# Adjacency weights kept in 4 by 4 quads of blocks instead of whole rows

## The edit

The 256 blocks of `v_sb` are placed otherwise. Each quad of 4 by 4 blocks is contiguous in a partition. In a quad above the diagonal the blocks lie row by row, in one below it column by column, and in one on the diagonal the first two rows lie by rows and the last two by columns. The copy in memory is put in the same order by the host. Where a tile's part was read as one run per block row (128 to 512 columns, 4 bytes each), it is now one run per partition, or one run per block column, where the rows and the columns of the tile allow it. The first tile takes three loads instead of two; all others take as many as before. Readers of `v_sb` take a block by `v_block`, or four blocks of a row by `v_row`, which below the diagonal and in the last two rows of a diagonal quad are 128-column runs with a stride. Branches for strips on GpSimd, which no step used, are dropped.

```diff
+def block_at(r, q):
+
+    i, j, a, b = chunk_of(r), chunk_of(q), r % G, q % G
+    if i < j or i == j and a < 2:
+        at = a * G + b
+    elif i > j:
+        at = b * G + a
+    else:
+        at = 2 * G + b * 2 + a - 2
+    return ((i * NC_ + j) * G * G + at) * P
+
+
+def block_step(r, c):
+
+    return block_at(r, c * G + 1) - block_at(r, c * G)
+
+
+def runs_of(first, end, c0, c1):
+
+    if block_step(first, c0 // CW) == P and block_step(end - 1, c0 // CW) == P:
+        return [(first, end, c0, c1)]
+    if first % G < 2 and block_step(first, c0 // CW) == P:
+        return [(first, 2, c0, c1)] + runs_of(2, end, c0, c1)
+    return [(first, end, at, at + P) for at in range(c0, c1, P)]
 
 
 PARTS = []
+LOADS = []
 _at = 0
 for _t in TILES:
     for _part in (row_part(*_t), col_part(*_t)):
-        _b0, _b1, _c0, _c1 = _part
-        if _b1 > _b0:
-            PARTS.append((_t, _part, _at))
-            _at += (_b1 - _b0) * P * (_c1 - _c0)
+        if _part[1] <= _part[0]:
+            continue
+        for _run in runs_of(*_part):
+            _b0, _b1, _c0, _c1 = _run
+            _size = (_b1 - _b0) * (_c1 - _c0)
+            if LOADS and LOADS[-1][0] == _t and LOADS[-1][2] == _size and LOADS[-1][1] + LOADS[-1][3] * _size == block_at(_b0, _c0 // P):
+                LOADS[-1][3] += 1
+            else:
+                LOADS.append([_t, block_at(_b0, _c0 // P), _size, 1, _at])
+            PARTS.append((_t, _run, _at))
+            _at += P * _size
 
 X_PARTS = [(0, 4), (4, NB)]
-X_AFTER = [max(n for n, p in enumerate(PARTS) if p[0][0] == g) for g in range(len(X_PARTS))]
-TILE_NEEDS = {t: 16 * len([p for p in PARTS if p[0] == t]) for t in TILES}
+X_AFTER = [max(n for n, load in enumerate(LOADS) if load[0][0] == g) for g in range(len(X_PARTS))]
+TILE_NEEDS = {t: 16 * len([load for load in LOADS if load[0] == t]) for t in TILES}
+
+
+def last_load(t):
+    return max(n for n, load in enumerate(LOADS) if load[0] == t)
...
-        v_sb = sb("v_sb", [P, NB, N])
+        v_sb = sb("v_sb", [P, NB * N])
...
+        def v_block(r, q):
+            return v_sb[:, block_at(r, q):block_at(r, q) + P]
+
+        def v_row(m, q0, q1):
+
+            at, step = block_at(m, q0), block_step(m, chunk_of(q0))
+            if step == P:
+                return v_sb[:, at:at + (q1 - q0) * P]
+            quad_end = (chunk_of(m) * NC_ + chunk_of(q0) + 1) * G * CW
+            columns = v_sb[:, quad_end - (G - q0 % G) * step:quad_end]
+            return columns.rearrange("p (q m) -> p q m", m=step)[:, 0:q1 - q0, (at - quad_end) % step:(at - quad_end) % step + P]
...
-                t = pe.transpose(wt[:, n % 2, q * P:(q + 1) * P], v_sb[:, strip_first(m, c) + q, m * P:(m + 1) * P], ident[:, :])
+                t = pe.transpose(wt[:, n % 2, q * P:(q + 1) * P], v_block(strip_first(m, c) + q, m), ident[:, :])
...
-                               v_sb[:, m, c * CW + q0 * P:c * CW + q1 * P],
+                               v_row(m, c * G + q0, c * G + q1),
...
-            v.tensor_tensor(strip(m, c), v_sb[:, m, first * P:first * P + width], other, ALU.add).then_inc(s_ready, 1)
+            rows = v_row(m, first, (c + 1) * G)
+            out = strip(m, c)
+            if len(rows.shape) == 3:
+                out, other = (ap.rearrange("p (q m) -> p q m", m=P) for ap in (out, other))
+            v.tensor_tensor(out, rows, other, ALU.add).then_inc(s_ready, 1)
...
-            block = v_sb[:, m, m * P:(m + 1) * P]
+            block = v_block(m, m)
...
-            for t, (b0, b1, c0, c1), at in PARTS:
-                size = (b1 - b0) * P * (c1 - c0)
-                src = v_in[at:at + size].rearrange("(p k m) -> p k m", p=P, k=b1 - b0)
-                sp.dma_start(v_sb[:, b0:b1, c0:c1], src).then_inc(tile_in[t], 16)
-                if t in LOADED_TILES and (t, (b0, b1, c0, c1), at) == [p for p in PARTS if p[0] == t][-1]:
+            for n, (t, first, size, count, at) in enumerate(LOADS):
+                src = v_in[at:at + count * P * size].rearrange("(k p m) -> p k m", p=P, k=count)
+                dst = v_sb[:, first:first + count * size].rearrange("p (k m) -> p k m", k=count)
+                sp.dma_start(dst, src).then_inc(tile_in[t], 16)
+                if t in LOADED_TILES and n == last_load(t):
```

More of the change, by code:

```diff
@@ L238 @@
 QUAD = G * CW
-POOL_STRIPS = [n for (kind, what) in POOL_STEPS if kind == "strip" for n in what]
 Z_STEPS = 2
@@ L346, in build @@
         s_ready = sem("s_ready")
-        s_pool_ready = sem("s_pool_ready")
-        v_turned = sem("v_turned")
         k_ready = sem("k_ready")
@@ L374, in wait_s @@
         def wait_s(engine, s):
[L376 to L379, removed]
+            engine.wait_ge(s_ready, s + 1)
+        def v_block(r, q):
[7 more added lines that the diff above has]
+            return columns.rearrange("p (q m) -> p q m", m=step)[:, 0:q1 - q0, (at - quad_end) % step:(at - quad_end) % step + P]
         def strip(m, c):
@@ L443, in pe_strip @@
             if n >= 2:
[L444 to L448, removed]
+                wait_s(pe, TURNED_STRIPS[n - 2])
             for q in range(strip_width(m, c) // P):
-                t = pe.transpose(wt[:, n % 2, q * P:(q + 1) * P], v_sb[:, strip_first(m, c) + q, m * P:(m + 1) * P], ident[:, :])
+                t = pe.transpose(wt[:, n % 2, q * P:(q + 1) * P], v_block(strip_first(m, c) + q, m), ident[:, :])
             t.then_inc(wt_ready, 1)
@@ L551, in pe_program @@
                     pe_turn(pe, (kind, what))
[L554 to L558, removed]
         def act_gate(act, s):
@@ L620, in act_program @@
                     act_stack(act, *what)
-                elif kind == "strip":
-                    act_strip(act, *what)
                 elif kind == "gate":
@@ L850, in pool_program @@
                     pool_z(g, *what)
-                elif kind == "strip":
-                    pool_s(g, *what)
                 elif kind == "diagonal":
@@ L875, in sp_program @@
                 for k, (first, end) in enumerate(X_PARTS):
-                    if (t, (b0, b1, c0, c1), at) == PARTS[X_AFTER[k]]:
+                    if n == X_AFTER[k]:
                         sp.dma_start(z_sb[:, first:end, :], x[:, first:end, :]).then_inc(x_in[k], 16)
```

## The program it belongs to

```python
# layer 1
K = 0.5 * (adj + adj.T) * sigmoid(u @ u.T)
d = rsqrt(maximum(K.sum(-1), 1e-12))
x1 = layernorm(x + w_scale * (K * d[:, None] * d[None, :]) @ x)
# layer 2
A = adj + eye(2048)
out = layernorm(x1 + (A @ x1) / A.sum(-1, keepdims=True))
```

## Baseline

| what | value |
|---|---|
| time, median of 2 runs | 132.22 us (131.78 to 132.66) |
| time of the profiled execution | 132.2 us |
| span in the profile, slowest core | 130.5 us (cores: 128.8 to 130.5) |
| TensorE matmuls busy | 112.2 us (86%) |
| VectorE, ScalarE, GpSimd busy | 74.0, 56.5, 30.3 us |
| DMA | 16652 packets, 20.73 MB, mean 159 GB/s |
| mean granted TensorE clock, slowest core | 0.953 |

### One profiled run, no edit

One profiled execution on the slowest core, in us unless ns is written; L12 is line 12 of the kernel. 1 busy time (PEld: TensorE's weight loads), 2 busy tenths in 40 slices (PEclk: granted clock), 3 DMA queues, 4 the chain that ended last, 5 costly groups with the idle time before them and its releaser, 6 DMA issues.

```text
span 130.5 us, 2267 instructions; the slowest of 8 cores (128.8 to 130.5 us)
## 1 busy us (share of the span) xinstructions
PE 112.2 (86%) x672; PEld 60.4 (46%) x672; DVE 74.0 (57%) x275; ACT 56.5 (43%) x217; POOL 30.3 (23%) x71
## 2 busy tenths in 40 slices
PE   5759489999758989999898799998999999999920
PEld 4548267355636437443344444322433334557810
DVE  1864547755988397464917821007999000067993
ACT  4535855776885759749385547211000001001000
POOL 6010013140021015044050713402445000003242
PEclk9986955999999999999999999999999999999996
DMA  3799999999999999999996000000000000000022
GB/s 63 195 304 233 304 277 272 285 324 332 258 316 308 316 292 329 305 294 300 326 309 227 9 0 0 5 0 0 0 0 3 5 0 0 0 0 0 5 80 80
DMA packets 16652, 20.73 MB, mean 159 GB/s; under 512 B 1024, under 2 KB 11776, under 8 KB 16640
## 3 DMA queue, kind: packets, MB, share of 16 engines
q1 hardware_dynamic: 16640, 20.58, 53.0%
HBM read 20.05 MB, written 0.52 MB: 158 GB/s over the span
## 4 chain that ended last, share of the span: by engine, by line
PE 40%; SPq 27%; DMA 19%; issue 4%; DVE 4%; POOL 2%; ACT 2%; POOLq 1%; DVEq 0%
SPq L868 20%; PE acc L513 19%; PE acc L468 12%; DMA k_sb<-in_w 11%; DMA v_sb<-in_v 8%; SPq L874 5%; SPq L877 3%; PE kt L491 2%; PE wt L526 2%; PE wt L450 2%; POOL rstd L837 1%; PE gate L524 1%; PE wt L499 1%; PE gate L460 1%; DVE k_sb L746 1%
## 5 line engine op out<-in xcount | busy, mean ns | idle before, releaser
L468 PE MATMUL acc<-k_sb,z_sb 128*64 128x512 f32 x128 | 32.1, 609 | 0.8 <-POOL z_sb L791 0.8
L590 ACT ACTIVATE k_sb<-kt 128x256 f32<-128x256 f32 (+1 forms) x71 | 23.2, 344 | 7.6 <-PE kt L491 7.5
L564 ACT ACTIVATE gate<-gate 128x512 f32<-128x512 f32 (+3 forms) x40 | 19.9, 520 | 14.4 <-PE gate L460 14.2
L450 PE MATMUL wt<-ident,v_sb 128*128 128x128 f32 x104 | 19.4, 314 | 7.6 <-DMA v_sb<-in_v 7.6
L681 DVE SCALAR_TENSOR_TENSOR k_sb<-k_sb,gate 128x512 f32<-128x512 f32 (+3 forms) x40 | 23.3, 604 | 4.3 <-ACT gate L564 4.0
L673 DVE TENSOR_TENSOR k_sb<-v_sb,wt 128x512 f32<-128x512 f32 (+3 forms) x32 | 18.4, 585 | 12.3 <-PE wt L450 12.2
L513 PE MATMUL acc<-v_sb,u_both 128*64 128x512 f32 (+1 forms) x128 | 24.5, 541 | 0.0
L450 PEld LDWEIGHTS wt<-ident,v_sb 128*128 128x128 f32 x104 | 13.3, 158 | 14.6 <-DMA v_sb<-in_v 13.0
L491 PE MATMUL kt<-ident,k_sb 128*128 128x128 f32 x113 | 16.5, 276 | 0.0
L513 PEld LDWEIGHTS acc<-v_sb,u_both 128*64 128x64 f32 x128 | 9.0, 137 | 14.5 <-issue 12.8
L491 PEld LDWEIGHTS kt<-ident,k_sb 128*128 128x128 f32 x113 | 13.0, 141 | 5.5 <-issue 2.0
(11 more groups left out here) (72 smaller groups left out, 99.4 us busy)
## 6 DMA issues: line engine op xcount, KB each, us to landing
v_sb<-in_v SPq DMA_DIRECT2D x21, 512.0 KB, 10.9
v_sb<-in_v SPq DMA_DIRECT2D x20, 256.0 KB, 6.8
k_sb<-in_w SPq DMA_DIRECT2D x4, 512.0 KB, 12.8
k_sb<-in_x SPq DMA_DIRECT2D x1, 512.0 KB, 5.9
v_sb<-in_v SPq DMA_DIRECT2D x2, 192.0 KB, 5.7
z_sb<-in_x SPq DMA_DIRECT2D x1, 384.0 KB, 8.7
out_x<-k_sb SPq DMA_DIRECT2D x1, 256.0 KB, 2.0
out_x<-k_sb SPq DMA_DIRECT2D x1, 192.0 KB, 1.9
```

The lines of the kernel that those rows point to most:

```text
L450: t = pe.transpose(wt[:, n % 2, q * P:(q + 1) * P], v_sb[:, strip_first(m, c) + q, m * P:(m + 1) * P], ident[:, :])
L468: mm = pe.matmul(acc[C * h:C * (h + 1), pair, :], z_sb[:, place(m), :], k_row(m, 2 * pair + h), start=(m == 0), stop=True, skip_group_chec ...
L564: act.activation(ap, ap, ACT.Sigmoid).then_inc(gate_ready, 1)
L590: act.activation(dst, src, ACT.Copy, accum_out=row_parts[:, place(q), turned_slot(g):turned_slot(g) + 1]).then_inc(kt_kept, 1)
```

## On the chip

The edit saved 1.6% of the run time.

| | kernel before | with the change |
|---|---|---|
| time, median | 132.82 us (10 runs) | 130.45 us (11 runs) |
| ratio | | 0.984 (95% interval 0.980 to 0.988) |
| spans of the cores, profiled execution | 128.8 to 130.5 us | 126.8 to 129.4 us |
| DMA packets | 16652 | 10268 |

The kernel is faster by 1.6%, with an interval of 1.2 to 2.0%. The forecast was 127.5 us.

What follows compares the result with a forecast made beforehand. The prediction took loads to bound the kernel up to 70 us, with TensorE the second limit. From 132.2 us it took 3.8 us of waiting for weights and 1 us of clock: 127.4, predicted as 127.5, range 123.5 to 131.8.

Steps and rivals of the forecast that it cites:

- Loads bound the kernel up to 70 us, TensorE close behind: Up to 70 us the 16 DMA engines are busy 0.94 to 1.03; TensorE is busy 28.6 of 30 us from 40.
- A packet has a cost beside its bytes: In the loads, 50 ns per 820-byte packet and 72 ns per 1365; about 340 GB/s for packets twice as long.
- Memory shared by the eight cores sets the rate: For the loads, memory behind all eight cores sets the 300 GB/s, so nothing changes: 132 us.
- How far earlier the loads end: At about 340 GB/s the loads would end some 6 to 8 us earlier.
- TensorE gives back half of its 7.6 us of waiting for weights: TensorE waited 7.6 us for weights; half of that, 3.8 us, was taken off the time.
- 1 us back from the clock: 4 us could return where TensorE's clock was 0.83 and 0.66; the forecast took 1 us.
- The strided readers stay as fast: Second product, reading below the diagonal with a stride, keeps 486 to 643 ns a matmul; otherwise up to 5 us slower.
- the 3/8 of the forecast: Share of the second product's 25 us below the diagonal; taking half as long again, it would add 5 us.

## Looking back

### Why the prediction was wrong

The main cause of the measured 1.6% is that the loads move more bytes per us while all eight cores load: 302.9 GB/s a core before and 319.8 with the change, means over the cores from 15 to 65 us, with 16652 packets cut to 10268. With the runs cut back to their old lengths, and so laid block by block in memory instead of one partition's bytes side by side, but the places and readers of the change kept, the kernel took 137.3 us where the kernel before took 134.4 on the same chip, and the rate fell to 292 GB/s: nothing of the gain is left. The kernel before with only the order of its runs in memory changed to the same block-by-block order took 137.3 us too (134.3 for the kernel before on that chip), at 291.5 GB/s. So with the same runs in the same order, the new places in SBUF and the strided readers neither give nor cost anything that shows; length of the run is what gives, and order is a second thing that takes. One end is open: with the new places and readers, the old run lengths, and one partition's runs near each other but 512 bytes apart, the kernel loaded at 294 GB/s and not at 303 (ratio 1.010). Whether the gaps cost that, or the places do after all in this order, isn't shown.

Point by point:

- **Loads bound the kernel up to 70 us, TensorE close behind: right for the slowest core.** Its chain after is the same, shifted: the last load on it lands at 67.8 instead of 69.1 us, the second product starts at a mean over the cores of 89.7 instead of 91.0.
- **A packet has a cost beside its bytes: right in kind, the size was the step that failed.** The forecast read 265 GB/s in the stretch of the 512-byte runs and 305 later, laid a line through 50 ns for packets of 820 bytes and 72 ns for packets of 1365, which puts some 17 ns on each packet whatever its size, and came to 340 GB/s and loads that end 6 to 8 us earlier. The packets' own median durations (27, 46, 84 and 159 ns for 512 bytes to 4 KB) give 8 ns. 6384 packets fewer at 8 ns, over 16 engines, are 3.2 us of loading in place of 6 to 8. The reading behind it was false as well: the early stretch is slow for another reason, since with 2 KB runs in the place of the 512-byte ones it still ran at a mean of 266 GB/s on eight cores (265 before). Alone on a core the same kernel loads at 368 GB/s there, so most of the early shortfall comes from the other cores at work. What the change does give there, 328 to 368 GB/s on one core, is lost in that.
- **Memory shared by the eight cores sets the rate: named as the way to no change, and half right.** One core alone moves 395 GB/s with the change and 365 to 371 without; eight move 320 and 303 each. The sharing takes a fifth of the rate, but didn't hide the run length: the change is worth about 7% of the rate alone and 5.6% among eight. The Trainium skill, HBM Reference, Specifications, says the two cores of a domain share its bandwidth, about 358 GB/s each against about 425 for one alone. The direction is what these runs show, though none of them has just two cores loading; the numbers here are lower on both sides, 320 and 395, and they decide.
- **How far earlier the loads end: 6 to 8 us forecast, 1.3 us on the chain measured.** At the higher rate 0.9 MB more had arrived by 65 us (50 us at 17 GB/s), worth 2.8 us at 303 GB/s. The end keeps less of it: the steady rate ends before the loads do. In the 2 us from 65 us the mean DMA share of a core was 0.97 to 1.08 before and 0.39 to 0.98 after. With the change about 1 MB a core was still to come at 65 us, and half of it, the 0.5 MB of `in_x` for the residual, is issued only when TensorE has come far enough with the first product: at 64.5 to 66.8 us, after SyncE had waited for it for 6.5 to 8.1 us (66.4 to 67.8 us before, when the weights alone still kept the engines busy). How much of the loss is due to this and how much to TensorE taking over the chain isn't shown.
- **TensorE gives back half of its 7.6 us of waiting for weights, the 3.8 us of the sum: too much.** Over the cores that wait was 8.2 us in the mean before and 6.3 after, 1.9 us less, and not 3.8. On the profiled core it only fell from 7.6 to 6.9 us. On cores 1, 5 and 6 the chain after no longer waits for a load from 39 to 45 us on; there TensorE has taken over.
- **1 us back from the clock: wrong, it was nothing.** The mean granted clock of the cores was 0.964 before and 0.962 after. The low stretches only moved: on the slowest cores from 0.66 at 15 to 25 us to 0.68 at 5 to 15 us and 0.91 at 40 to 55 us.
- **The strided readers stay as fast: right.** 486/564/643 ns a matmul in the second product (shortest, median, longest), 486/565/643 before. That holds although more is read with a stride than the 3/8 of the forecast: with the lower halves of the diagonal quads it is half of the rows of blocks.

The sum was 132.2 - 3.8 - 1 = 127.4 us, and the range ended at 123.5 and 131.8: 130.45 lies inside it, but the forecast gain of 4.7 us was twice the measured 2.4. Both terms were too large, and behind the first stood loads 6 to 8 us earlier, because a rate of a whole stretch was taken for the cost of its packets. The forecast gave 0.72 to a gain of over 2%; the measured 1.6% is within 2%, which had 0.23.

How steep the road is, from mean load rates in the stretch named and the start of the second product (mean over the cores):

| kernel | GB/s | second product starts |
|---|---|---|
| before, runs in block-by-block order | 291.5 (15 to 65 us) | 94.6 us |
| change, runs cut back, block by block | 292.1 (15 to 65 us) | 95.1 us |
| change, short runs near each other with gaps | 294.4 (15 to 65 us) | 93.7 us |
| before | 302.9 (15 to 65 us) | 91.0 us |
| change | 319.8 (15 to 65 us) | 89.7 us |
| change, one run per partition in every load | 323.0 (15 to 65 us) | 88.9 us |
| before, one core alone | 371 (25 to 40 us) | 82.4 us |
| change, one core alone | 395 (25 to 40 us) | 81.7 us |

The rows come from three chips, so differences of 1% between the eight-core kernels are not to be leaned on. The bottom two show about where the floor is: 24 GB/s more move the start by 0.7 us and the time by 0.2, because TensorE sets it. Between 320 and 371 GB/s lies the largest step, 7 us; the loads of the first 15 us are in it as well, 213 GB/s on eight cores with the change and 268 to 287 on one.

### What to carry to other kernels

Read the cost of a packet from the durations of packets of different sizes, not from the mean rates of two stretches; here those differed for other reasons, above all because eight cores load at once. When a load is cut into runs, look at both sides: the length of the run that the destination allows, and whether one partition's runs lie next to each other in memory. Making each load one run per partition gets both (ratio 0.968 here, against 0.984 for the change, each to the kernel before on its own chip). Before pricing faster loads, find the floor: run the kernel on one core, where the memory isn't shared; here it gave 122 us with either layout, and I take that as an estimate of the best that faster loads could reach.

### What the runs showed that I had not expected

- The order in memory matters with the same packets: block by block instead of partition by partition costs 2.2% of the time (1.0 to 3.3%) and takes the rate from 303 to 291.5 GB/s. Why it does, the runs don't show. On the kernel before, its 1 KB packets took a mean of 62 ns in that order and 55 ns in the old one, with the same median of 46.
- Eight cores slow each other from the first loads on: a mean of 265 GB/s before and 266 with the change from 5 to 15 us, against 328 and 368 for one core alone. The kernel before takes 134.4 us on eight cores and 122.2 on one, on one chip. Most of the difference is in the start of the second product, 91.0 against 82.4 us, though the 91.0 is from the chip where that kernel takes 132.8.
- The loads depend on TensorE too. With the change the DMA share is down to 0.39 to 0.98 from 65 to 67 us; about 1 MB a core is still to come, but half of it is a load that is issued only when TensorE has got through part of the first product, at 64.5 to 66.8 us. Before, the share was 0.97 to 1.08 there.
